# A fused two-layer FFN kernel: h handled ahead of x1 in each round, and two reorderings in the setup

**Trace summary.** One profiled execution on the slowest core, in us unless ns is written; L12 is line 12 of the kernel. 1 busy time (PEld: TensorE's weight loads), 2 busy tenths in 40 slices (PEclk: granted clock), 3 DMA queues, 4 the chain that ended last, 5 costly groups with the idle time before them and its releaser, 6 DMA issues.

```text
span 194.4 us, 4021 instructions
## 1 busy us (share of the span) xinstructions
PE 178.7 (92%) x1346; PEld 122.2 (63%) x1346; DVE 131.2 (67%) x333; ACT 73.9 (38%) x166; POOL 58.5 (30%) x90
## 2 busy tenths in 40 slices
PE   2899999779999999999999999999999999999993
PEld 1778556456676565555656556564767678788882
DVE  3698977465962767887786867668743789513951
ACT  0657465425324455644556445564321300031000
POOL 5352300000260464326542443420366132121000
PEclk9999999999999999999999999999999999999998
DMA  3997706069698234224222521152326934533993
GB/s 121 310 311 160 238 8 216 0 161 329 147 345 326 80 91 143 61 64 152 79 59 61 171 62 54 57 164 57 119 87 203 325 122 136 188 108 113 381 343 137
DMA packets 25788, 30.55 MB, mean 157 GB/s; under 512 B 7464, under 2 KB 16808, under 8 KB 25768
## 3 DMA queue, kind: packets, MB, share of 16 engines
q1 hardware_dynamic: 21968, 20.25, 33.2%
q0 software_dynamic: 3328, 9.96, 16.5%
q10 hardware_dynamic: 472, 0.09, 0.2%
HBM read 19.54 MB, written 6.55 MB: 134 GB/s over the span
## 4 chain that ended last, share of the span: by engine, by line
PE 75%; DVE 10%; issue 6%; ACT 5%; DMA 2%; SPq 0%; DVEq 0%
PE ps L1117 17%; PE ps L1065 8%; PE ps L992 6%; PE ps L966 6%; PE ps L1075 5%; ACT xT_all L398 4%; PE ps L1040 4%; PE ps L1092 4%; DVE xT_all L553 4%; PE ps L1090 3%; DVE cT L761 3%; PE ps_ct L1117 3%; PE ps L1007 2%; PE ps L1121 2%; DMA x_all<-in_L_ffn_W 2%
## 5 line engine op out<-in xcount | busy, mean ns | idle before, releaser
L1117 PE MATMUL ps<-G,xT_all 128*128 128x512 f32 x168 | 48.9, 414 | 0.0
L347 POOL DMA_INDIRECT lz<-L_z_dram,idx_l x16 | 15.7, 983 | 79.1 <-PE ps L1104 50.7
L1117 PEld LDWEIGHTS ps<-G,xT_all 128*128 128x128 f32 x168 | 29.0, 189 | 10.0 <-issue 5.8
L398 ACT ACTIVATE xT_all<-ps 128x512 fp32r<-128x512 f32 (+1 forms) x36 | 14.7, 454 | 40.3 <-PE ps L1075 30.5
L453 ACT ACTIVATE gel<-ps,bsess 128x256 f32<-128x256 f32 x64 | 25.1, 476 | 12.7 <-PE ps L1027 12.7
L553 DVE TENSOR_TENSOR xT_all<-ps,xT_all 128x512 fp32r<-128x512 f32 (+2 forms) x37 | 18.9, 512 | 11.7 <-ACT xT_all L398 11.2
L356 POOL DMA_INDIRECT WT<-L_dram,idx_l x16 | 15.4, 961 | 21.3 <-PE ps L1121 16.4
L553 DVE TENSOR_TENSOR x_all<-x_all,ps 128x512 f32<-128x512 f32 x21 | 13.5, 682 | 8.8 <-PE ps L1257 8.6
L1065 PE MATMUL ps<-W,cT 128*128 128x512 f16 x64 | 16.6, 381 | 1.8 <-issue 1.2
L331 POOL DMA_INDIRECT wsel<-in_L_cond_W_sess,idx_w x16 | 16.0, 1001 | 6.8 <-DVE onehot L557 3.9
L1092 PE MATMUL ps<-az,xT_all 128*128 128x256 f32 x64 | 16.3, 337 | 0.0
(11 more groups left out here) (186 smaller groups left out, 270.4 us busy)
## 6 DMA issues: line engine op xcount, KB each, us to landing
az<-AT SPq DMA_DIRECT2D x64, 64.0 KB
out<-x_all SPq DMA_DIRECT2D x15, 256.0 KB, 2.6
x_all<-in_x SPq DMA_DIRECT2D x3, 1024.0 KB, 6.6
L_dram<-xT_all SPq DMA_DIRECT2D x4, 512.0 KB, 9.1
x_all<-in_L_ffn_W SPq DMA_DIRECT2D x2, 512.0 KB, 4.5
x_all<-in_L_cond_base_weight SPq DMA_DIRECT2D x4, 256.0 KB, 6.6
x_all<-in_x SPq DMA_DIRECT2D x2, 512.0 KB, 5.8
x_all<-in_L_cond_lora_B_w SPq DMA_DIRECT2D x4, 256.0 KB, 8.0
```

The costliest lines, as they stand in the source:

```text
L347: nc.gpsimd.indirect_dma_start(lz[:, t % 2, :].bitcast(F32), None, L_z_dram, bass.IndirectOffsetOnAxis(idx_l[:, t:t + 1], 0)).then_inc(s_l ...
L398: return nc.scalar.activation(dst, src, ACT.Copy)
L1117: mm(dst, xT_all[:, t, a * KC + j, :], G[:, c, j, :], start=i == 0, stop=False, skip_group_check=True)
```

**Timings so far.**

| what | value |
|---|---|
| median of 3 runs | 196.65 us (196.53 to 196.69) |
| the profiled execution | 196.16 us, its span 194.4 us |
| TensorE clock granted, mean | 0.997 of full speed |
| busy, share of the span | PE 92%, VectorE 67%, ScalarE 38%, GpSimd 30% |
| chain that ended last | PE 75%, VectorE 10%, issue 6%, ScalarE 5%, DMA 2% |

**Task.**

```python
# layer 0
h   = gelu(einsum('bct,bch->bht', x * cmask, W_sess[ids]) + b_sess[ids])     # hidden
c   = (einsum('bht,hs->bst', h, W2) + b2) * tmask                           # cond
W   = (int4(qweight) - zero) * scale                                        # 512 x 512, fp16
x   = x + (c.astype(fp16) @ W + bias)                                       # f, then x1
# layer 1
r   = x @ Wb.T + bb + (x @ A_l[lora].T) @ B_l[lora].T                       # lora: h = x @ A_l.T
H   = r @ W + b
z   = r @ A
# routing from some rows and columns of H and z: softmax over 8 experts,
# top-2 threshold, sigmoid mask, renormalised -> p_mix, one row for two tokens
x   = x + H + 16/32 * (z * p_mix) @ Bmat
```

**Modification.** Four lists are reordered; no instruction is added or taken away.

- ScalarE's list: in the setup, A_hi(3) comes ahead of f_copy(0). In a round, hT_hi comes ahead of x_hi.
- VectorE's list: in the setup, the last unpack comes ahead of cT_copy(0). In a round, mask_h comes ahead of make_x1, and x_lo goes to the end, behind hT_lo and cT_copy.
- TensorE's list: in a round, h_transpose comes after two matmuls of the main product, then the other three or two, then x1_transposes. After the loop h_transpose(14) comes ahead of x1_transposes(15).

```diff
@@ ScalarE, setup
             A_hi(2)
+            A_hi(3)
             f_copy(0)
-            A_hi(3)
             x_hi(0)
@@ ScalarE, round
                 z_lo(n - 2)
+                hT_hi(n - 2)
                 if n - 1 < NT:
                     x_hi(n - 1)
-                hT_hi(n - 2)
@@ VectorE, setup
             A_lo(1)
+            unpack(3).then_inc(s_deq, 1)
             cT_copy(0)
-            unpack(3).then_inc(s_deq, 1)
             A_lo(2)
@@ VectorE, round
                     sum_hz(n - 2)
+                if 2 <= n < NT + 2:
+                    mask_h(n - 2)
                 if n - 1 < NT:
                     make_x1(n - 1)
-                if 2 <= n < NT + 2:
-                    mask_h(n - 2)
                 if n < NT:
                     make_c(n)
-                if n - 1 < NT:
-                    x_lo(n - 1)
                 if 2 <= n < NT + 2:
                     hT_lo(n - 2)
                 if n < NT:
                     cT_copy(n)
+                if n - 1 < NT:
+                    x_lo(n - 1)
@@ TensorE, round
-                main(t, at, 3 if n % 3 < 2 else 2)
+                main(t, at, 2)
+                h_transpose(n - 2)
+                main(t, at + 2, 3 if n % 3 < 2 else 2)
                 x1_transposes(n - 1)
-                h_transpose(n - 2)
-                main(t, at + (3 if n % 3 < 2 else 2), 2)
                 c_transposes(n)
@@ TensorE, after the loop
             main(4, 9, 5)
+            h_transpose(NT - 2)
             x1_transposes(NT - 1)
-            h_transpose(NT - 2)
```

**Predicted.** The prediction took chains of waits in the setup and the twelve rounds as the bound, ahead of a TensorE tail almost without gaps. Gains 2.2 + 0.7 = 2.9 us gave 193.7 us; own range 193.0 to 194.5, wider range 192.5 to 195.8.

**Effect.** Run time went down by 1.1%.

The changed kernel took 194.24 us (median of 4 runs, 194.01 to 194.82) beside 196.59 us for the kernel before on the same chip (4 runs, 196.25 to 196.69): a ratio of 0.989, interval 0.9871 to 0.991. It is faster by 2.35 us; 2.9 were forecast, and 193.7 us.

A forecast was written before the change was run, and what follows sets the result against it.

The forecast's parts named there:

- The setup: Before the loop: ffn(0) starts 1.20 us earlier, L(1) no longer waits for A_lo(3); L(1) moves by 2.2 us.
- Rival (a): In the setup, L(1) or what follows runs into another wait; only 1.1 of one edit stays, 194.8 us; chance 0.12.
- The rounds: Twelve rounds of the loop over n: each 6.05 us against 6.11, together 0.7 us gained.
- ffn to the sum: In a round, from ffn to the start of sum_hz: 2.31 us, not moved by the change.
- the sum to c_transposes: In a round, from sum_hz's start to c_transposes: 2.07 us, was 2.01, so 0.06 lost; TensorE and c arrive together.
- c_transposes to hidden: In a round, from c_transposes to hidden: 0.35 us.
- hidden to ffn: In a round: 1.32 us in place of 1.44, gelu's first activation gating ffn, with 0.05 from ScalarE to TensorE.
- Rival (d): In the rounds, a late mask_h delays h_transpose and both transposes behind it; at 0.40 late, 197.6 us; chance 0.05.
- rival (c): In the rounds, mask_h's wait for the sum costs nothing; c ends at S + 1.88 (S: sum_hz's start); 193.2; chance 0.06.
- The tail: The pass after the loop: ffn(15) gains under 0.3, x1(15) loses 0.32; taken as nothing, 0.2 us either way.
- Rival (b): In the rounds, c reaches TensorE 0.13 after its end, ffn gains nothing; rounds 6.22, time 195.7 us; chance 0.14.
- Rival (e): The setup's gain is lost before the loop, on L_z's store, the fetches or the constants; 196.6 us; chance 0.05.

**Why the prediction was right, and where it was not.**

**The setup: right, and 0.2 under.** Forecast 2.2, measured 2.39. By the starts in the timeline, less 0.77, ffn(0) comes at 37.27 for 37.43 and L(1) at 39.21 for 39.43. The forecast took TensorE as free at 37.43, the modelled end of the transposes ahead, and ffn(0) starts 0.16 before that; from z_back to L(1) are 0.39, where I had 0.46. Rival (a) is refuted: no wait stands at L(1), and the two parts measured by themselves add up.

**The rounds: the step that failed.** Forecast a gain of 0.7; measured a loss of 0.19. In the ordinary round three of its four terms are right in size: ffn to the sum 2.33 (forecast 2.31), the sum to c_transposes 2.06 (2.07), c_transposes to hidden 0.34 (0.35). The fourth, hidden to ffn, was forecast as 1.32 and measures 101.78 to 103.17 = 1.39. Its mechanism was right, gelu gates ffn in place of cT, but the term for the way from ScalarE to TensorE was taken as 0.05 from x1's way in the earlier trace rows, and it is 0.12, inside the stated bounds of 0 to 0.13 and next to their upper end. These 0.07 are as much as the whole gain of a round, forecast as 0.06. The experiment with gelu's wait listed first makes the term true (0.055), and then the rounds take 6.04, as the sum of 6.05 had it.

**One term was right by luck.** The 2.07 from the sum to c_transposes was added up for TensorE from 0.57 and 0.77, and in the earlier trace rows these two lengths hold waits, 0.27 for c and 0.23 for x1. Without them TensorE is earlier: h_transpose waits 0.20 for mask_h, which was to have a cover of 0.08, and x1_transposes loads at 100.71, 1.33 after the sum and not 1.62. The term came out because c ends 2.01 after the sum, where 1.99 was forecast.

**The second loss in the rounds was not seen ahead.** Rival (d) named the mechanism, a mask_h that comes late and holds TensorE, and asked what could stretch the pair of the earlier trace rows; it found no row. The trace of the kernel before has some: in its four rounds with a gather mask_h takes 0.37 to 0.38 beside the multiplication. What stretches the path in the changed kernel is this multiplication, in three rounds: at mask_h 0.17 later at h_transpose and 0.16 in that round, at x1 0.11 and 0.12. The three together cost 73.74 − 73.39 = 0.35.

**The wait of mask_h, rival (c): refuted.** The pair sum_hz to mask_h takes 99.71 − 99.38 = 0.33, where the earlier trace rows had 0.32; from sum_hz to x1, which does not wait for the sum, are 0.21 (98.57 − 98.36). By the rule of the Trainium skill, VectorE: DVE Perf Modes, section "The DRAIN you can't avoid", under which a semaphore after each instruction costs nothing extra, the two would be alike; here they differ by 0.12.

**The tail: 0 ± 0.2 forecast, +0.13 measured.** It is the sum of gains and losses: ffn(15)'s round takes 5.76 in place of 6.11, x1(15) comes 0.2 later behind mask_h (from that ffn to tile 5's main product 4.12 in place of 3.92), h_to_z(14), which waited 0.45 for hT_lo before, does not wait (0.27 gained), and the gather for tile 5 now makes TensorE wait 0.54.

**Why the time is near all the same.** The sum forecast was −2.9, the parts measured are −2.39, +0.19 and +0.13, −2.07; the medians differ by 2.35. What the rounds lack, 0.9, is partly made good by the 0.2 of the setup and by the scatter of the runs. That 194.24 lies in the forecast's own range, 193.0 to 194.5, with its second term gone is in part luck. Rival (b) has its price per round (6.22) in three rounds but for another reason: c came as forecast. Rival (e) is refuted by the first ffn of the loop.

Not tried: hidden's fourth batch in a bank other than ffn's, which would take the gate of gelu away.

**What to carry to other kernels.**

When a wait is taken away, work out the next gate to the same precision as the gain: here the next gate let ffn start only 0.05 earlier, and a way of 0.05 taken from another pair of engines, 0.07 too short, decided. Look at a row's bracket before taking a length from it: two lengths of the forecast held waits. Idle time ahead of a wait in a hand-ordered list is the cheapest place for work that somebody else waits for; both setup edits did this and gave 1 us each. An instruction that is put on the path inherits its neighbours: see what the other engines do at that moment in every kind of round, not in one.

**What the runs showed of the hardware that was not expected.**

- Where a wait stands among several of one TensorE instruction mattered: with gelu's wait last of three ffn loaded 0.12 us after the activation's end, with it first 0.055, and the twelve rounds went from 73.74 to 72.70. The runs do not show why.
- A GpSimd multiplication of 128x64 beside a VectorE instruction made the latter longer: 0.29 to 0.46 for mask_h, 0.68 to 0.78 for x1. Where x1 started 0.18 ahead of the multiplication (87.69, the changed kernel), x1 kept its 0.68 and the multiplication took 0.65 in place of 0.30. An indirect DMA issued on GpSimd beside mask_h did not make it longer (0.29); beside x1 one did once, to 0.74 (95.09, the kernel before).
- A pair of VectorE instructions in which the second waits for the first took 0.33 from start to start, and a pair in which the second does not wait for the first took 0.21.
